# First attention: the next batch's first matrix in the output's banks, a second state tile, and the other work spread over all twelve steps

### Which function is being tuned?

```python
def _pinv(a, iters=6):
    ...
    z = jnp.swapaxes(a, -1, -2) / (col * row)
    for _ in range(iters):
        az = a @ z
        z = 0.25 * z @ (13.0 * I - az @ (15.0 * I - az @ (7.0 * I - az)))
    return z

attn1 = softmax(einsum('bhid,bhjd->bhij', q, k_l))
attn2 = softmax(einsum('bhid,bhjd->bhij', q_l, k_l))
attn3 = softmax(einsum('bhid,bhjd->bhij', q_l, k))
out = attn1 @ _pinv(attn2) @ (attn3 @ v) + conv(v, res_kernel)
out = x + (concat_heads(out) @ w_out + b_out)
```

### What does the change do?

The start matrix is written to banks 6 and 7 and no longer waits for the last ST of the batch before, but for the residual of the batch before that. ST becomes two tiles, taken in turn. start(b + 1) comes before turn1(b + 1); ScalarE evicts the start matrix (opened) and then the transposes (turned1), and makes UU of the old state (closed) behind the first scalings of the next batch. Project is cut in two, and the pieces in FRONT and BACK move: scores3 from behind step 2 to step 3, scores1 from 4 to 5, the two attends from 3 and 5 to 4 and 6; on VectorE top3 from 2 to 3, total3 from 4 to 5, next to top1; on ScalarE exps3 is called at 3 in place of 2, and the eviction of the attends at 7 in place of 6.

```diff
@@ tiles
-        ST = ts("ST", [128, H, SW])
+        ST = ts("ST", [128, 2, H, SW])
@@ tensor
-                def project(b):
+                def project(b, part):
                     if b:
                         pe.wait_ge(sem("f_pt"), upto(b - 1, 2, 2))
-                    for j in range(4):
...
+                    for j in range(2):
+                        w = W_QKV + (2 * part + j) * 128
+                        last = nc.tensor.matmul(PS[:, bank(b, 1 + part), j * UL:(j + 1) * UL],
+                                                MA[0:KP, w:w + 128], XAP[:, b, :], start=True, stop=True)
+                    last.then_inc(sem("f_pk" if part else "f_pq"), 1)
...
                 def start(b):
                     pe.wait_ge(sem("f_w0"), upto(b, 1, 1))
+                    if b > 1:
+                        pe.wait_ge(sem("f_res"), upto(b - 2, 3, 3))
                     for q in range(2):
-                        if b:
-                            pe.wait_ge(sem("f_st"), upto(b - 1, STEPS, STEPS - 1 + q))
                         for h in range(4 * q, 4 * q + 4):
-                            last = nc.tensor.matmul(PS[0:NL, PINV + q, h % 4 * SW:(h % 4 + 1) * SW],
+                            last = nc.tensor.matmul(PS[0:NL, TAIL + q, h % 4 * SW:(h % 4 + 1) * SW],
                                                     AA[:, b, h, 0:NL], AA[:, b, h, :], start=True, stop=True)
                         last.then_inc(sem("f_m0"), 1)
@@ step
                             pe.wait_ge(sem("f_y0"), upto(b, 2, q + 1))
-                        x = NN if n else ST
+                            if b:
+                                pe.wait_ge(sem("f_st"), upto(b - 1, STEPS, STEPS - 1 + q))
+                        x = NN if n else ST[:, b % 2, :, :]
@@
-                FRONT = {0: project, 1: values, 2: scores3, 4: scores1, 7: turn3, 9: weigh, 10: turn_weighed, 11: turn1}
-                BACK = {3: lambda b: attend(b, 0), 5: lambda b: attend(b, 1), 8: out_proj}
+                FRONT = {0: project_q, 1: project_k, 2: values, 3: scores3, 5: scores1, 7: turn3, 9: weigh, 10: turn_weighed}
+                BACK = {4: lambda b: attend(b, 0), 6: lambda b: attend(b, 1), 8: out_proj}
@@ body
                     if b + 1 < B:
                         start(b + 1)
+                        turn1(b + 1)
@@ scalar
-                FRONT = {0: query, 2: exps3, 6: exps1, 8: turned3, 9: weighed, 11: turned1}
-
-                def body(b):
-                    if b:
-                        act.wait_ge(sem("f_u"), upto(b - 1, 1, 1))
+                FRONT = {0: query, 3: exps3, 6: exps1, 8: turned3, 9: weighed}
+
+                def opened(b):
+                    if b > 1:
+                        act.wait_ge(sem("f_u"), upto(b - 2, 1, 1))
                     for q in range(2):
                         act.wait_ge(sem("f_m0"), upto(b, 2, q + 1))
-                        both = heads4(PS[0:NL, PINV + q, 0:4 * SW])
...
+                        both = heads4(PS[0:NL, TAIL + q, 0:4 * SW])
+                        nc.scalar.mul(ST[0:NL, b % 2, 4 * q:4 * q + 4, 0:NL], both[:, :, 0:NL], RCK[:, 0:1])
+                        nc.scalar.copy(ST[0:NL, b % 2, 4 * q:4 * q + 4, SMALL], both[:, :, SMALL]).then_inc(sem("f_y0"), 1)
+
+                def closed(b):
+                    act.wait_ge(sem("f_st"), upto(b, STEPS, STEPS))
+                    nc.scalar.mul(UU[0:NL, b % 2, :, :], ST[0:NL, b % 2, :, SMALL], RC[:, 0:1]).then_inc(sem("f_u"), 1)
+
+                def body(b):
...
                             else:
                                 act.wait_ge(sem("f_y0"), upto(b, 2, q + 1))
+                                if b:
+                                    act.wait_ge(sem("f_td"), upto(b - 1, STEPS, STEPS - 1 + q))
...
+                        if b and it == 0:
+                            closed(b - 1)
                         for k in (2 * it, 2 * it + 1):
-                            if b and k == 6:
+                            if b and k == 7:
                                 attended(b - 1)
                             if b + 1 < B and k in FRONT:
                                 FRONT[k](b + 1)
-                    act.wait_ge(sem("f_st"), upto(b, STEPS, STEPS))
-                    nc.scalar.mul(UU[0:NL, b % 2, :, :], ST[0:NL, :, SMALL], RC[:, 0:1]).then_inc(sem("f_u"), 1)
+                    if b + 1 < B:
+                        opened(b + 1)
+                        turned1(b + 1)
@@ vector
-                FRONT = {0: (key,), 1: (value,), 2: (top3,), 4: (total3,), 5: (top1, inverse3), 6: (shift1,), 7: (total1,),
+                FRONT = {1: (key,), 2: (value,), 3: (top3,), 5: (total3, top1), 6: (shift1, inverse3), 7: (total1,),
                          8: (inverse1,), 10: (small,)}
```

More of the change, by code:

```diff
@@ L606, in _, with project_q, project_k @@
             def _(pe):
-                def project(b):
+                def project(b, part):
                     if b:
                         pe.wait_ge(sem("f_pt"), upto(b - 1, 2, 2))
-                    for j in range(4):
[L612 to L616, removed]
+                    for j in range(2):
[3 more added lines that the diff above has]
+                    last.then_inc(sem("f_pk" if part else "f_pq"), 1)
+                def project_q(b):
+                    project(b, 0)
+                def project_k(b):
+                    project(b, 1)
                 def values(b):
@@ L784, in sums, with project_both @@
                     last.then_inc(sem("n_sums"), 1)
-                ALONG = {0: project, 1: values, 3: scores3, 5: scores1, 7: turn3}
+                def project_both(b):
+                    project(b, 0)
+                    project(b, 1)
+                ALONG = {0: project_both, 1: values, 3: scores3, 5: scores1, 7: turn3}
                 proj(0, 0)
@@ L860, in weighed @@
                                    ).then_inc(sem("f_wx"), 1)
-                FRONT = {0: query, 2: exps3, 6: exps1, 8: turned3, 9: weighed, 11: turned1}
-                def body(b):
-                    if b:
-                        act.wait_ge(sem("f_u"), upto(b - 1, 1, 1))
+                FRONT = {0: query, 3: exps3, 6: exps1, 8: turned3, 9: weighed}
+                def opened(b):
+                    if b > 1:
+                        act.wait_ge(sem("f_u"), upto(b - 2, 1, 1))
                     for q in range(2):
                         act.wait_ge(sem("f_m0"), upto(b, 2, q + 1))
-                        both = heads4(PS[0:NL, PINV + q, 0:4 * SW])
-                        nc.scalar.mul(ST[0:NL, 4 * q:4 * q + 4, 0:NL], both[:, :, 0:NL], RCK[:, 0:1])
-                        nc.scalar.copy(ST[0:NL, 4 * q:4 * q + 4, SMALL], both[:, :, SMALL]).then_inc(sem("f_y0"), 1)
+                        both = heads4(PS[0:NL, TAIL + q, 0:4 * SW])
[5 more added lines that the diff above has]
+                def body(b):
                     for it in range(ITERS):
@@ L878, in body @@
                                 act.wait_ge(sem("f_y0"), upto(b, 2, q + 1))
-                            nc.scalar.mul(SA[:, 4 * q:4 * q + 4, c0:SW], ST[0:NL, 4 * q:4 * q + 4, c0:SW], S_D
+                                if b:
+                                    act.wait_ge(sem("f_td"), upto(b - 1, STEPS, STEPS - 1 + q))
+                            nc.scalar.mul(SA[:, 4 * q:4 * q + 4, c0:SW], ST[0:NL, b % 2, 4 * q:4 * q + 4, c0:SW], S_D
                                           ).then_inc(sem("f_sa"), 1)
+                        if b and it == 0:
+                            closed(b - 1)
                         for k in (2 * it, 2 * it + 1):
-                            if b and k == 6:
+                            if b and k == 7:
                                 attended(b - 1)
@@ L928, in _ @@
                 weighed(0)
+                act.wait_ge(sem("n_rck"), 1)
+                opened(0)
                 turned1(0)
-                act.wait_ge(sem("n_rck"), 1)
                 for b in range(B):
                     body(b)
+                closed(B - 1)
                 attended(B - 1)
@@ L970, in _ @@
                 nc.gpsimd.memset(ON[:, :], 1.0).then_inc(sem("n_ones"), 1)
-                pads = [P3[D:128, :, :, :], ST[D:128, :, :], NN[D:128, :, :], PT[D:128, :, :, :], UU[D:128, :, :, :]]
+                pads = [P3[D:128, :, :, :], ST[D:128, :, :, :], NN[D:128, :, :], PT[D:128, :, :, :], UU[D:128, :, :, :]]
                 for i in range(B):
@@ L1086, in body @@
                                     dve.wait_ge(sem("f_m1"), upto(b, STEPS, 2 * it + q + 1))
-                                    v.scalar_tensor_tensor(out=NN[0:NL, own, :], in0=ST[0:NL, own, :], scalar=N_S,
+                                    v.scalar_tensor_tensor(out=NN[0:NL, own, :], in0=ST[0:NL, b % 2, own, :], scalar=N_S,
                                                            in1=heads4(PS[0:NL, PINV + q, 0:4 * SW]),
@@ L1092, in body @@
                                     dve.wait_ge(sem("f_td"), upto(b, STEPS, 2 * it + q + 1))
```

(2 more changed lines are left out.)

### Where does the old version spend its time?

The page is one execution under the profiler, slowest core; times in us unless marked ns, Lnnn a source line. Parts: engine busy times, 40 slices in busy tenths (PEclk is TensorE's granted clock), DMA queues, the critical chain, the costliest instruction groups (busy, mean ns, idle before and its releaser), DMA issues. The chain is left out here.

```text
span 835.5 us, 17371 instructions
## 1 busy us (share of the span) xinstructions
PE 715.2 (86%) x5936; PEld 545.1 (65%) x5936; DVE 484.6 (58%) x943; ACT 356.4 (43%) x842; POOL 267.8 (32%) x259
## 2 busy tenths in 40 slices
PE   3465978899999999999883999859999999983996
PEld 0144768798888888888763676547666666553675
DVE  2355574867868587685444333345777777644342
ACT  2032452444354434453223666344555555541342
POOL 6911333444444453535322112302222222113121
PEclk9999968999999999999965999966999999995798
DMA  8000000000000000000000000000000000000000
GB/s 298 3 1 0 2 1 2 1 2 2 2 1 2 1 2 2 2 2 2 1 1 0 1 0 0 0 1 1 1 1 0 0 0 0 1 1 1 4 12 11
DMA packets 4545, 7.60 MB, mean 9 GB/s; under 512 B 3528, under 2 KB 3528, under 8 KB 4232
## 3 DMA queue, kind: packets, MB, share of 16 engines
q10 hardware_dynamic: 576, 5.07, 1.6%
q1 hardware_dynamic: 3912, 1.76, 0.9%
HBM read 6.28 MB, written 0.55 MB: 8 GB/s over the span
## 5 line engine op out<-in xcount | busy, mean ns | idle before, releaser
L953 POOL TENSOR_TENSOR STD<-STD,NN 91x492 f32<-91x492 f32 (+1 forms) x96 | 103.9, 1098 | 160.3 <-DVE NN L1087 137.0
L707 PE MATMUL PS<-ST 128*91 128x123 f32 x768 | 93.1, 273 | 4.1 <-ACT ST L871 2.5
L707 PE MATMUL PS<-NN 128*91 128x123 f32 (+1 forms) x768 | 88.8, 267 | 8.8 <-DVE NN L1087 8.0
L1087 DVE SCALAR_TENSOR_TENSOR NN<-ST,PS 91x492 f32<-91x492 f32 x96 | 61.7, 660 | 53.0 <-PE PS L707 52.7
L707 PEld LDWEIGHTS PS<-NN 128*91 128x91 f32 x768 | 80.5, 159 | 18.1 <-DVE NN L1087 14.9
L707 PEld LDWEIGHTS PS<-ST 128*91 128x91 f32 x768 | 84.1, 160 | 10.8 <-ACT ST L871 4.1
L1649 DVE TENSOR_SCALAR CL<-PS,K 128x270 f32<-128x270 f32 x144 | 65.9, 495 | 17.8 <-ACT EX L1595 7.0
L1543 PE MATMUL PS<-QR,KA 128*128 128x270 f32 x256 | 74.1, 414 | 0.0
L879 ACT ACTIVATE STD<-ST 91x492 f32<-91x492 f32 (+1 forms) x96 | 51.4, 562 | 48.9 <-DVE ST L1093 48.7
L1595 ACT ACTIVATE EX<-CL,NG 128x540 f32<-128x540 f32 x64 | 47.3, 740 | 41.2 <-DVE CL L1649 41.2
L1093 DVE SCALAR_TENSOR_TENSOR ST<-PS,STD 91x492 f32<-91x492 f32 (+1 forms) x96 | 55.9, 599 | 15.4 <-POOL STD L953 7.9
(11 more groups left out here) (300 smaller groups left out, 1416.2 us busy)
## 6 DMA issues: line engine op xcount, KB each, us to landing
MB<-mat ACTq DMA_DIRECT2D x1, 2304.0 KB, 12.4
TP<-taps ACTq DMA_DIRECT2D x1, 1204.0 KB, 15.0
WI<-wide ACTq DMA_DIRECT2D x1, 890.0 KB, 5.6
MA<-mat ACTq DMA_DIRECT2D x1, 550.0 KB, 6.9
out<-OS SPq DMA_DIRECT2D x8, 45.0 KB
CO<-const SPq DMA_DIRECT2D x1, 324.0 KB, 3.7
XA<-xpatch SPq DMA_DIRECT2D x1, 256.0 KB, 2.9
CO<-const SPq DMA_DIRECT2D x1, 256.0 KB, 3.6
```

The lines of the kernel that those rows point to most:

```text
L707: last = nc.tensor.matmul(PS[0:NL, PINV + q, h % 4 * SW + c0:(h % 4 + 1) * SW], x[:, h, 0:NL], x[:, h, c0:SW], start=True, stop=True)
L953: nc.gpsimd.tensor_tensor(TD[:, 4 * q:4 * q + 4, c0:SW], SA[:, 4 * q:4 * q + 4, c0:SW], NN[0:NL, 4 * q:4 * q + 4, c0:SW], ALU.subtract).th ...
L1087: v.scalar_tensor_tensor(out=NN[0:NL, own, :], in0=ST[0:NL, own, :], scalar=N_S, in1=heads4(PS[0:NL, PINV + q, 0:4 * SW]), op0=ALU.mult, o ...
```

### How fast was the old version?

| what | value |
| --- | --- |
| median of 3 runs | 835.42 us (833.9 to 836.63) |
| time of the profiled execution | 837.26 us, span 835.5 us |
| mean granted clock of TensorE | 0.923 |
| PE busy | 715.2 us (86%) |
| DVE busy | 484.6 us (58%) |
| ACT busy | 356.4 us (43%) |
| POOL busy | 267.8 us (32%) |
| one VectorE update to NN, four heads (L1087) | 0.66 us, 96 of them |
| one VectorE update to ST, four heads (L1093) | 0.60 us in the mean, 96 of them |

### What did the forecast say?

The prediction took TensorE to bound the first attention. Stalls of 1.4 and 0.9 us less 0.16 at the seam gave about 2.2 us per body, 15 us over seven bodies: 850 us, range 840 to 858.

### What happened to the run time?

Change in run time: +1.1%.

The changed kernel took 843.58 us (median of 4 runs, 843.46 to 844.74), the kernel before 834.66 us (4 runs, 826.08 to 836.63). The ratio is 1.0112, with a 95% interval of 1.0071 to 1.0153. A second measurement beside the kernel before gave 842.98 against 835.63 us, ratio 1.0087 (1.0053 to 1.012). The change made the kernel slower by about 1%.

What follows compares the result with a forecast made beforehand.

Steps and rivals of the forecast that it cites:

- TensorE bounds the loop: In the middle of the first attention TensorE sets the time, busy 34.49 of 36.00 us; only its idle gaps can change.
- The stall at step 6: Before step 6, a 9.3 us state chain against 8.1 us of TensorE work: stall about 1.2 us, 0.2 more between halves.
- The stall at step 7: Before step 7, VectorE's chain of 4.7 us against 3.0 us of TensorE work: stall 1.7 us where it was 0.77.
- The seam: Between batches, turn1 removes TensorE's 0.16 us idle before the first step matrix; seven times that, some 1 us gained.
- The sum: Per body 1.4 + 0.9 - 0.16, about 2.2 us lost; seven bodies carry next-batch work, so 15 us slower.
- The other side: If VectorE's small operations and the exponentials overlap better, no stall at steps 6 and 7: 829 us; chance of faster 0.14.

### Why was the prediction right in its direction and its range, and which terms missed?

**The main cause.** The changed kernel is about 1% slower because exponentials that now come late stand on ScalarE ahead of work that the running chain waits for. The change runs the eight exponentials of the next batch's third softmax one step later, and ScalarE has them in its program ahead of the scaling of the state that the current batch needs. The scaling, GpSimd's difference and VectorE's update of the state then all run late, and TensorE, busy without a break there before, idles 1.40 us before step 6 (steps counted from 0) and takes 0.34 us longer for it, in each of the six middle bodies. With the smaller growth of the stall before step 7, from 0.77 to 1.00 us, this outweighs what the new seam between two batches gains. With nothing moved but this one call, behind the scaling, the kernel took 822.5 us against 843.0 for the changed kernel in the same runs, and a body 34.34 us in place of 36.95. With the exponentials' whole chain put back one step earlier, the kernel took 829.9 us and a body 35.26. Both remove the stall, by different means, and they leave the seam, the attends and the scores where the change put them.

**TensorE bounds the loop, so only its gaps count.** Right. Its busy time per body stayed about the same (33.95 us of the 35.46 from start matrix to start matrix in the kernel before, 33.88 us of 36.97 in the changed one) and the body followed the gaps: 35.46 us before, 36.94 with the stalls, 34.34 with nearly none.

**The stall at step 6.** The forecast let the state of step 5 wait for the late maximum, the exponentials, the scaling and GpSimd's difference, against TensorE's 8.1 us of work, and gave 1.2 us and 0.2 between the halves. Measured: 1.40 and 0.34. The chain was right, link by link: from the start of step 3 to that of step 6 it took 9.56 us (248.03 to 257.59) where 9.3 had been added up. The cost of 1.74 us was 0.3 us more than forecast.

**The stall at step 7.** This is the term that missed most. VectorE was said to be late with the sums total3 and the maximum top1 between the state update and NN, and the forecast was a stall of 1.7 us in place of 0.77; it came out at 1.00, 0.7 us a body less than forecast. The chain of VectorE was 4.39 us (257.59 to 261.98) where 4.7 had been added up; and TensorE's side was 3.4 us, not 3.0, because step 6 was drawn out by the wait of its second half. That wait had been charged to the body as a loss of its own at step 6 (0.2 us in the forecast, 0.34 measured) and was not taken off here: the same time, counted twice.

**The seam.** The forecast said that 0.16 us of idle time before the first step was "nearly all the change can give there", seven times that, some 1 us. This term was too small as well. The seam alone, with all other pieces left where they had been, made a body 0.38 us shorter and the loop 5.7 us (280.3 against 286.1), and the kernel took 826.87 us against 836.22. Seven seams at 0.38 us are 2.7 us: beside the idle time, the work behind the start matrix follows its beginning after 1.74 us, where it had to wait for the eviction and followed after 2.04. About 1.4 us are in the first body, which the forecast left out: there step 0 had waited 1.33 us and run, with the projection behind it, at the low clock (2.84 us against 1.88). The last 1.6 us are the attends of the last batch, at a granted clock of 0.66 in the one execution and 1.00 in the other, and no run shows that the seam caused that.

**The sum.** Forecast: 16 us lost by the spreading, 1 us gained at the seam, 15 us slower. In the loop of the profiled executions: 14.7 us lost, 5.7 us gained, 9.0 us slower; without the 1.6 us of the last attends, which stand in both terms, 13.1 lost and 4.1 gained. Of the 14.7 us, six times 1.86 are the middle bodies, 2.3 the first one (38.9 us against 36.6 with the seam alone) and 1.3 the last. A middle body was forecast to grow by 2.2 us and grew by 1.48: 0.7 less at step 7 and 0.2 more gained at the seam, against 0.3 more lost at step 6, which leaves 0.1 us that these three do not explain. The time, 843.58 us, fell in the range of 840 to 858, but the growth of 8.9 us is 6 us under the 15 forecast: the direction and the path at step 6 were right, while the range was wide enough to hold the misses at step 7 and at the seam.

**The other side.** It was said that better overlap could leave no stall and give 829 us. The changed kernel does not do this. But the order of ScalarE's program alone, not faster engines, stood between the two: the run with the one call moved came to 822.5 us. Its stall at step 6 is gone and that at step 7 is 0.20 us.

**What stays open.** Outside the loop the two profiled executions differ by 6.5 us ahead of it and 3.8 us behind. Ahead of it, four matmuls of the same shape took 1.65 us in the one and 0.92 us in the other:

```profile
85.45 1.65 PE L760 MATMUL PS<-XAP,MA 96*128 96x192 f32 x4
```

```profile
85.00 0.92 PE L768 MATMUL PS<-XAP,MA 96*128 96x192 f32 x4
```

(TensorE's timeline, the first of the kernel before, the second of the changed one.) The run with only total3, VectorE's sums of the third softmax, put back behind step 4 also took the long form, 1.65 us, and 130.8 us ahead of the loop, so it is not tied to the old kernel. The length is that of the low clock: in the changed kernel the same group took 1.65 us at 78.53, where the granted clock was 0.50 (77 to 80 us). But in the kernel before the granted clock on record is 1.00 from 75 to 97 us, although its groups took the long form there. So the clock is the likely cause and not a shown one, and what decides the form in an execution was not tried.

### What carries over to other kernels?

When work for the next item is woven between the steps of a chain, look on every engine, not only on the busiest, at what stands in program order behind the piece that is moved: a piece that waits for late data holds up everything behind it, even where its own time would fit. Put what the current chain needs first and the long, patient piece behind it; here that order, on an engine busy 42% of the time, changed the kernel by 20.5 us, 15.7 of them in the six middle bodies. And time the parts of a mixed change alone: this one was a gain of 5.7 us and a loss of 14.7 us in the loop, 1.6 us of each being TensorE's clock at its end.

### What was not expected of the hardware?

Two VectorE operations on 91x8 elements with two inputs in SBUF took 0.16 us each with GpSimd idle, and 1.07 and 1.14 us while it ran its two subtractions of SBUF tiles (1.2 us each); the kernel before shows the second of them at 1.08 us, also beside GpSimd. A reduction with one input took 0.68 us beside GpSimd (in the kernel before, from 257.35, all of it beside GpSimd's subtraction) and 0.67 us without. The wait shows as busy time of the VectorE operation, not as idle time before it. The Trainium skill, in SBUF — State Buffer, section "Who interferes with whom", says that a VectorE instruction with two SBUF inputs contends with a GpSimd instruction that reads SBUF, and that the one that comes second waits until the other is done. The traces agree: each of the two ended about when one of GpSimd's two halves of 1.2 us did. Here a small operation of this kind cost up to its neighbour's length, and putting it into a gap of VectorE was free only where GpSimd was idle too.

With total3 put back behind step 4, TensorE stalled 2.40 us before step 6 in each middle body. In four of six this was followed by matmuls at the low clock (in one, granted 0.50 from 264 to 266 us, an attend's group 0.87 us against 0.54) and the body took 0.7 us longer, 37.1 against 36.4; in the other two the clock stayed at 1.00. After the stalls of 1.40 and 1.00 us of the changed kernel the granted clock of the body was 1.00. The Trainium skill, in TensorE: Matmul & The Clock Gate, section "Part 1: The HAM clock gate", says that the clock has only these two levels, 1.2 and 2.4 GHz; the window shows the lower of them.
